# Scores computed once, exponentials turned unscaled, division after the product with v

### What is the reference?

```python
q, k, v = proj(Wq, bq), proj(Wk, bk), proj(Wv, bv)      # 16 x 8 heads x 512 x 32
scores = einsum('bhqd,bhkd->bhqk', q, k) / sqrt(32)
mask = adj + eye(n) > 0
scores = where(mask[:, None], scores, -inf)
attn = softmax(scores, axis=-1)
out = einsum('bhqk,bhkd->bhqd', attn, v)                # back to 16 x 512 x 256
h = x + out @ Wo.T + bo
x1 = (h - mu) * rsqrt(var + eps) * gamma + beta
feat = x1 @ fc_w.T + fc_b
logits = (feat @ q_w + q_b) + (feat @ k_w + k_b).T
masked = leaky_relu(logits + (1 - adj) * -1e9)
result = softmax(masked) @ feat + x1
```

### What does the change do?

The scores are made once, 128 queries by 512 keys, with 96 rows of contraction. VectorE adds the mask and takes the row minimum (the weights of q carry the negated scale), and ScalarE takes exp(minimum - score) with the row's sum. TensorE turns each tile of exponentials in four transposes, two steps later; ScalarE copies 17 of 32 turned tiles out of PSUM and VectorE 15. The product with v runs for 256 queries at a time, four times per batch, on unscaled exponentials. The reciprocals of the sums are widened on GpSimd, turned by TensorE, copied by ScalarE and multiplied in by VectorE as the product leaves its bank. The duplicate scores, the placed maxima, the turned masks, the padded q, the sums on GpSimd and by the ones matmul, and the large reciprocals are gone. Scores have two banks, turned exponentials two, the product one, and three are shared by a table. Every piece has a step of its own in a table for each engine, counted from its batch's first tile.

```diff
-POS = NG * NT * GH
-DVE_MASKED = (12, 14, 15, 26, 29)
-LEAD = 21
+TURN = 2
+ROOM = 3
+SCORED = 2
+TURNED = 2
+SHARED = 3
+DVE_COPIED = (0, 3, 10, 11, 12, 13, 20, 21, 22, 23, 24, 25, 26, 29, 31)
+PE_AT = {
+    "at3": 64, "et1": 64, "k1": 1, "rb1": 35, "pv3": 35, "at0": 68, "at1": 70, "op1": 40, "op0": 42, "v0": 11, "v1": 13,
+    "xt1": -19, "xt0": -18, "pv0": 14, "ht0": 48, "ht1": 48, "k0": -15, "fc1": 50, "fc0": 50, "kb": 52, "rb0": 20,
+    "q0": -10, "pv1": 25, "q1": -7, "et2": 59, "pv2": 28, "et3": 60, "at2": 61, "et0": 62}
...
+def tile(s):
+
+    return s // (TILES // NG), s // 2 % GH, 2 * (s // (TILES // PAIRS) % 2) + s % 2
...
+            def times_v(k, b):
...
+                for kt in range(NT):
                     for i in range(GH):
                         o = g * P + i * DH
+                        last = nc.tensor.matmul(o_bank[i * DH:(i + 1) * DH, 2 * half * P:2 * (half + 1) * P], v[:, kt, o:o + DH],
+                                                e_t[:, k % 2, kt, i, :], start=(kt == 0), stop=(kt == NT - 1))
...
+            def spread_recip(g, b):
+                pe.wait_ge(pool_done.sem, pool_done.of(f"rx{g}", b))
+                pe.wait_ge(*bank_read(f"rb{g}", b))
...
+            def scores(s, b):
+                g, i, qt = tile(s)
+                if s % (TILES // NG) == 0:
+                    pe.wait_ge(stacked[g].sem, stacked[g].of(f"stack{g}", b))
+                u, earlier = ago(s, SCORED)
+                pe.wait_ge(exp_done.sem, exp_done.of(u, b + earlier))
+                nc.tensor.matmul(sm_bank[(TILES * b + s) % SCORED][:, :], q_stack[g][:, i, qt * P:(qt + 1) * P], k_stack[g][:, i, :],
+                                 start=True, stop=True).then_inc(sm_done.sem, 1)
+
+            def turn(u, b):
+                pe.wait_ge(exp_done.sem, exp_done.of(u, b))
+                w, earlier = ago(u, TURNED)
+                copied = dve_copied if w in DVE_COPIED else act_copied
+                pe.wait_ge(copied.sem, copied.of(w, b + earlier))
+                n = TILES * b + u
+                for c in range(NT):
+                    last = nc.tensor.transpose(et_bank[n % TURNED][:, c * P:(c + 1) * P], e[:, n % ROOM, c * P:(c + 1) * P], ident[:, :])
+                last.then_inc(turned.sem, 1)
...
+            def copy_turned(u, b):
+                act.wait_ge(turned.sem, turned.of(u, b))
...
+                nc.scalar.copy(turned_to(u), et_bank[(TILES * b + u) % TURNED][:, :].rearrange("p (c n) -> p c n", c=NT)).then_inc(act_copied.sem, 1)
+
+            def exponential(s, b):
+                u, earlier = ago(s, ROOM)
+                act.wait_ge(min_done.sem, min_done.of(s, b))
+                act.wait_ge(turned.sem, turned.of(u, b + earlier))
+                n = TILES * b + s
+                k, (g, i, qt) = n % ROOM, tile(s)
+                nc.scalar.activation(e[:, k, :], sm_bank[n % SCORED][:, :], ACT.Exp, scale=-1.0, bias=row_min[:, k:k + 1],
+                                     accum_out=row_sum[:, g, qt, i:i + 1]).then_inc(exp_done.sem, 1)
...
+            def masked_minima(s, b):
...
+                nc.vector.tensor_tensor_reduce(bank[:, :], bank[:, :], mask[b % 2][:, qt * N:(qt + 1) * N], 1.0, -LOWEST,
+                                               ALU.add, ALU.min, row_min[:, k:k + 1])\
+                    .then_inc(min_done.sem, 1)
...
+            def o_normal(g, b):
...
+                nc.vector.tensor_tensor(o_raw[g][:, :], o_bank[:, :], recip_wide[g][:, :], ALU.mult).then_inc(done, 1)
```

More of the change, by code:

```diff
@@ L44, with steps, due, ago @@
 STACK = 3 * DH
-DVE_MASKED = (12, 14, 15, 26, 29)
-LEAD = 21
-FIRST, LAST = -1, NB + 1
+TURN = 2
[4 more added lines that the diff above has]
+DVE_COPIED = (0, 3, 10, 11, 12, 13, 20, 21, 22, 23, 24, 25, 26, 29, 31)
+FIRST, LAST = -1, NB + 1
+PE_AT = {
[3 rows of a table added]
+ACT_AT = {
[4 rows of a table added]
+DVE_AT = {
[3 rows of a table added]
+POOL_AT = {
[4 rows of a table added]
+SP_AT = {
+    "store0": 66, "x_again": 13, "adj": -15, "stack0": -15, "x": -46, "adj_again": 21, "store1": 57, "stack1": -2}
+def steps(at):
+    return [(name, -(a // TILES)) for name, a in sorted(at.items(), key=lambda item: item[1] % TILES)]
+def due(at, name, s, t):
+    b = t - at[name] // TILES
+    return b if at[name] % TILES == s and 0 <= b < NB else None
+def ago(s, n):
+    return (s - n) % TILES, (s - n) // TILES
 def on(t, off):
     return 0 <= t + off < NB
+def tile(s):
+    return s // (TILES // NG), s // 2 % GH, 2 * (s // (TILES // PAIRS) % 2) + s % 2
 class Signal:
@@ L64, in __init__, with of, all @@
         assert len(self.place) == len(steps)
-    def after(self, step, t):
+    def of(self, step, b):
         last = self.place[step]
+        t = b - self.offs[last]
         return self.by * sum(min(max(t + off + (n <= last), 0), NB) for n, off in enumerate(self.offs))
-PE_STEPS = [
[6 rows of a table removed]
-OFF = {name: off for _, name, off in PE_STEPS}
-FILLS = [name for _, name, _ in PE_STEPS if not name.startswith("pv")]
+    def all(self, name, b):
+        return max(self.of(step, b) for step in self.place if step[:-1] == name and step[-1].isdigit())
+FILLS = [name for name, _ in steps(PE_AT) if not name.startswith("pv") and name not in ("at1", "at3")]
+BANK = {
+    "at2": 2, "k1": 0, "v0": 0, "op0": 1, "op1": 2, "v1": 0, "xt0": 0, "xt1": 1, "q0": 0, "ht0": 2, "ht1": 1, "k0": 0,
+    "fc0": 0, "fc1": 1, "kb": 2, "q1": 0, "et0": 0, "et1": 1, "at0": 0, "et2": 2, "et3": 1, "rb0": 0, "rb1": 1}
+BANK["at1"], BANK["at3"] = BANK["at0"], BANK["at2"]
 READ_BY = {
@@ L223, in build @@
-        max_placed = [Signal(sem(f"max_placed{g}"), [("max", 1 - g)], 16) for g in range(NG)]
-        stored = [Signal(sem(f"stored{i}"), [("out", -2)], 16) for i in range(2)]
+        shared = [pb(f"shared{i}") for i in range(SHARED)]
+        bank_of = {name: shared[n] for name, n in BANK.items()}
+        tiles = [(s, 0) for s in range(TILES)]
+        sm_done = Signal(sem("sm_done"), tiles)
+        min_done = Signal(sem("min_done"), tiles)
+        exp_done = Signal(sem("exp_done"), tiles)
@@ new lines, in build @@
+        turned_tiles = [ago(s, TURN) for s in range(TILES)]
+        turned = Signal(sem("turned"), turned_tiles)
+        act_copied = Signal(sem("act_copied"), [u for u in turned_tiles if u[0] not in DVE_COPIED])
+        dve_copied = Signal(sem("dve_copied"), [u for u in turned_tiles if u[0] in DVE_COPIED])
+        pe_done = Signal(sem("pe_done"), steps(PE_AT))
+        act_done = Signal(sem("act_done"), steps(ACT_AT))
+        dve_done = Signal(sem("dve_done"), steps(DVE_AT))
+        pool_done = Signal(sem("pool_done"), steps(POOL_AT))
@@ new lines, in build @@
+        made = {"act": act_done, "dve": dve_done}
+        loads = steps(SP_AT)
+        adj_loaded = Signal(sem("adj_loaded"), [step for step in loads if step[0] in ("adj", "adj_again")], 16)
+        x_loaded = Signal(sem("x_loaded"), [step for step in loads if step[0] == "x"], 16)
+        h_loaded = Signal(sem("h_loaded"), [step for step in loads if step[0] == "x_again"], 16)
+        stacked = [Signal(sem(f"stacked{g}"), [step for step in loads if step[0] == f"stack{g}"], 16 * 6) for g in range(NG)]
@@ new lines, in store, with iteration @@
+            def store(half, b):
+                sp.wait_ge(dve_done.sem, dve_done.of(f"fin{half}", b))
+                c = 2 * half
+                sp.dma_start(rows(out, b, c, c + 2), h[b % 2][:, c:c + 2, :]).then_inc(stored[half].sem, 16)
+            def iteration(t):
+                for s in range(TILES):
+                    if (b := due(SP_AT, "store0", s, t)) is not None:
+                        store(0, b)
+                    if (b := due(SP_AT, "x_again", s, t)) is not None:
+                        for half in range(2):
+                            sp.wait_ge(stored[half].sem, stored[half].of(f"store{half}", b - 2))
+                        sp.dma_start(h[b % 2][:, :, :], rows(x, b)).then_inc(h_loaded.sem, 16)
+                    if (b := due(SP_AT, "adj", s, t)) is not None and b > 0:
+                        sp.wait_ge(dve_done.sem, max(dve_done.all("mask", b - 1), dve_done.all("l_max", b - 2)))
+                        sp.dma_start(adj_in[:, :, :], rows(adj, b)).then_inc(adj_loaded.sem, 16)
+                    if (b := due(SP_AT, "stack0", s, t)) is not None:
+                        stack(0, b)
+                    if (b := due(SP_AT, "x", s, t)) is not None and b > 0:
+                        sp.wait_ge(pe_done.sem, pe_done.all("xt", b - 1))
+                        sp.dma_start(x_in[:, :, :], rows(x, b)).then_inc(x_loaded.sem, 16)
+                    if (b := due(SP_AT, "adj_again", s, t)) is not None:
+                        sp.wait_ge(dve_done.sem, max(dve_done.all("mask", min(b + 1, NB - 1)), dve_done.all("l_max", b - 1)))
+                        sp.dma_start(adj_in[:, :, :], rows(adj, b)).then_inc(adj_loaded.sem, 16)
+                    if (b := due(SP_AT, "store1", s, t)) is not None:
```

(214 more changed lines are left out.)

982 lines of the change are left out of this document (351 added, 631 removed), and 30 rows, old and new, of tables (ACT_AT, ACT_STEPS, DVE_AT, DVE_STEPS).

### What did one profiled run look like?

The page is one execution under the profiler, slowest core; times in us unless marked ns, Lnnn a source line. Parts: engine busy times, 40 slices in busy tenths (PEclk is TensorE's granted clock), DMA queues, the critical chain, the costliest instruction groups (busy, mean ns, idle before and its releaser), DMA issues. The chain is left out here.

```text
span 1104.8 us, 16668 instructions
## 1 busy us (share of the span) xinstructions
PE 1021.8 (92%) x5720; PEld 649.2 (59%) x5720; DVE 782.6 (71%) x1945; ACT 622.8 (56%) x1180; POOL 722.8 (65%) x415
## 2 busy tenths in 40 slices
PE   5789899999999999999999998999999999999866
PEld 4445565656656565665666564666656566665454
DVE  4667777877767787777778777777767767775432
ACT  2145466565646557575655657564555746566633
POOL 3056787675667667666777766576766657778740
PEclk9899999999999999999999999999989999999978
DMA  5677827576564667667374767646366663745010
GB/s 133 106 123 145 133 73 143 102 144 96 113 116 89 135 113 144 96 121 127 102 134 83 153 115 137 103 103 119 79 141 105 136 108 99 135 76 90 29 48 28
DMA packets 81571, 120.89 MB, mean 109 GB/s; under 512 B 9296, under 2 KB 36432, under 8 KB 81488
## 3 DMA queue, kind: packets, MB, share of 16 engines
q1 hardware_dynamic: 81488, 119.84, 56.8%
HBM read 52.44 MB, written 8.39 MB: 55 GB/s over the span
## 5 line engine op out<-in xcount | busy, mean ns | idle before, releaser
L708 ACT ACTIVATE e<-st_bank 128x512 f32<-128x512 f32 x512 | 307.4, 602 | 404.1 <-PE st_bank L526 223.5
L928 DVE CUSTOM_DVE_ANT_0 sm_bank<-sm_bank,masks 128x512 f32<-128x512 f32 x512 | 354.1, 693 | 155.3 <-PE sm_bank L534 152.2
L1009 POOL TENSOR_TENSOR e_sum<-e_sum,e 128x1024 f32<-128x1024 f32 x128 | 303.7, 2385 | 49.8 <-ACT e L708 49.8
L534 PE MATMUL sm_bank<-kt_hi,q_pad 128*128 128x512 f32 x512 | 281.9, 552 | 32.9 <-issue 28.0
L524 PE MATMUL st_bank<-q_stack,k_stack 97*128 97x512 f32 x432 | 197.7, 458 | 3.8 <-ACT e L708 3.0
L1009 POOL TENSOR_TENSOR e_sum<-e 128x1024 f32<-128x1024 f32 x64 | 152.2, 2378 | 67.9 <-ACT e L708 61.1
L526 PE MATMUL st_bank<-mask_t,ident_b 128*128 128x512 bf16 x432 | 169.2, 392 | 0.0
L524 PEld LDWEIGHTS st_bank<-q_stack,k_stack 97*128 97x128 f32 x432 | 81.5, 189 | 111.5 <-ACT e L708 103.3
L462 PE MATMUL o_bank<-e,v 128*32 128x512 f32 x1024 | 136.4, 605 | 0.7 <-ACT e L708 0.7
L505 PE MATMUL shared<-feat,z 128*128 128x256 f32 x512 | 134.5, 412 | 1.4 <-ACT z L651 1.4
L534 PEld LDWEIGHTS sm_bank<-kt_hi,q_pad 128*128 128x128 f32 x512 | 103.2, 202 | 44.5 <-issue 31.8
(11 more groups left out here) (131 smaller groups left out, 1836.7 us busy)
## 6 DMA issues: line engine op xcount, KB each, us to landing
adj_in<-in_adj SPq DMA_DIRECT2D x32, 1024.0 KB, 7.8
q_stack<-qt_hi SPq DMA_DIRECT2D x64, 256.0 KB, 9.7
k_stack<-kt_hi SPq DMA_DIRECT2D x64, 256.0 KB, 8.8
x_in<-in_x SPq DMA_DIRECT2D x16, 512.0 KB, 10.4
q_pad<-qt_hi SPq DMA_DIRECT2D x128, 64.0 KB, 7.7
q_stack<-qt_lo SPq DMA_DIRECT2D x32, 256.0 KB, 8.6
k_stack<-kt_lo SPq DMA_DIRECT2D x32, 256.0 KB, 11.9
h<-in_x SPq DMA_DIRECT2D x16, 512.0 KB, 3.8
```

The costliest lines, as they stand in the source:

```text
L534: nc.tensor.matmul(sm_bank[s % 2][:, :], q_pad[j // GH][:, j % GH, qt * P:(qt + 1) * P], kt_hi[j // GH][:, :], start=True, stop=True).then ...
L708: nc.scalar.activation(e[:, kt, i, :], st_bank[s % 2][:, :], ACT.Exp, scale=SCALE)\
L928: nc.vector.tensor_tensor_reduce(sm_bank[s % 2][:, :], sm_bank[s % 2][:, :], mask[nxt if off else par][:, qt * N:(qt + 1) * N], 1.0, LOWES ...
L1009: nc.gpsimd.tensor_tensor(e_sum[:, pair, :], a, b, ALU.add).then_inc(pool_done.sem, 1)
```

### What were the times without the change?

| | |
|---|---|
| time, median of 3 runs | 1103.16 us (1094.05 to 1104.35) |
| profiled execution | 1106.9 us, span 1104.8 us |
| PE busy | 1021.8 us, 92% |
| weight loads (PEld) | 649.2 us, 59% |
| DVE busy | 782.6 us, 71% |
| ACT busy | 622.8 us, 56% |
| POOL busy | 722.8 us, 65% |
| granted TensorE clock, mean | 0.971 |

### Did it help?

Run time went down by 7.4%.

The changed kernel takes 1019.39 us (1012.73 to 1022.96, 4 runs) against 1101.55 us for the kernel before in the same session: ratio 0.926, 95% interval 0.919 to 0.933, so 7.4% faster. The forecast was 1082 us, 1045 to 1130.

The account below looks back on a forecast made before the run. The prediction took TensorE to bound the kernel where the change acts. It summed 42 us to the first exponential, 16 batches of 62 us and a 50 us tail to 1084 us, and forecast 1082 us, range 1045 to 1130 us.

Parts of the forecast that it names:

- That TensorE's work falls by about 1 us or not at all: TensorE per batch: removed matmuls and added transposes nearly balance, so its work falls by about 1 us or not at all.
- The 136 new transposes: TensorE per batch: 128 transposes of exponentials and 8 of reciprocals are added, costing 16 to 17.7 us.
- The 59 removed matmuls (maxima and mask additions) at 0.23 us each, 13.6 us: TensorE per batch: 32 matmuls for the maxima and 27 mask additions go, 0.23 us each, saving 13.6 us.
- The column sums, turned masks and turned maxima: TensorE per batch: dropping the column sums and the turned masks was estimated to save 3.5 us.
- That queued work on VectorE and ScalarE costs TensorE one or two us a batch: Middle batches: other work queued on VectorE and ScalarE, with 17 added ScalarE copies, costs TensorE one or two us per batch.
- The chain from a score matmul's start to the end of its exponential's second instruction: Score tiles on two banks: matmul, masked minimum and exponential take some 2.3 us for two tiles, against 3.8 us at the old pace.
- That the old layout's 62 us is what TensorE's busy share says: Kernel before, middle stretch: TensorE, busy 934 of 971 us, bounds the batches of about 61.9 us.
- The ends, about 21 us: Before the first exponential and after the last: first exponential near 42 instead of 54.3 us, tail about 50 for 59 us.
- The rival, 1132 us with TensorE at 90%: ScalarE and VectorE hold back the score banks, a batch takes 65 us, total 1132 us; slower by over 1%: chance 0.25.

### Why was the prediction wrong?

Main cause, measured: in the changed kernel TensorE has 4.0 us less to do per batch (busy 57.1 us of a 57.5 us batch, against 61.1 of 62.3), because turning the exponentials costs it less than the maxima, mask additions and column sums did; and waits for other engines cost it no more than before, 1.0 us per batch against 1.5 us at full granted clock. That TensorE's work sets the pace in this layout shows where work was added: four matmuls more at each turn of the reciprocals were 35 us of work, and the span grew by 34.0 us. A batch fell from 61.9 to 57.4 us on average, 72.3 of the 88.9 us that the span lost, some 1 us per batch of it by a higher granted clock. The prediction had the direction right and the place wrong: it put the gain at the ends and left the batch at 62 us.

- *That TensorE's work falls by about 1 us or not at all.* This is the term that failed: it fell by 4.0 us. The 136 new transposes were priced at 0.12 to 0.13 us each, 16 to 17.7 us per batch, from one group of eight in the kernel before that lasts 1.04 us. But that length includes the whole duration of the last transpose, and the next instruction starts before it ends, 0.79 us after the first of the eight:

```profile
608.93 1.04 PE L399 MATMUL shared<-ident,x_in 128*128 128x128 f32 x8
609.72 0.48 PE L524 MATMUL st_bank<-q_stack,k_stack 97*128 97x512 f32 x1
```

That is 0.10 us each, 13.4 us for 136. In the changed kernel a group of four takes 0.36 us from start to start at best and 0.40 us on average at full granted clock, and all turning takes 13.6 us per batch there (13.9 us over the whole middle). With every tile turned twice TensorE was busy 13.4 us longer per batch, 0.105 us for each transpose added. The Trainium skill, "TensorE: Matmul & The Clock Gate", Part 4 (PE-mode transpose), gives about 275 ns for a 128 x 128 bf16 transpose in one kernel's context. The f32 transposes of this trace last as long (273 ns mean), but inside a group they start 0.11 us apart.
- *The 59 removed matmuls (maxima and mask additions) at 0.23 us each, 13.6 us.* Also too small: 15.2 us measured at full granted clock, 0.26 us each. The 0.23 us were the pitch of two of the same kind in a row; the average from start to start counts the changes between kinds too. The column sums, turned masks and turned maxima were priced well (3.5 us; 3.1 measured). Outside the sum stood 0.5 us that the product with v saves in four blocks instead of eight, and 1.0 us that everything else takes more.
- *That queued work on VectorE and ScalarE costs TensorE one or two us a batch.* Wrong. TensorE's idle time fell from 2.4 to 1.6 us per batch, and its waits for the exponentials come to 6.4 us in the whole run. The chain from a score matmul's start to the end of its exponential's second instruction was foreseen at 2.3 us; it took 2.4 us at the median, against 3.65 us for two tiles on average. It reached 4.3 us at the longest, so the room was enough on average and not for every tile. With 28 of 32 copies on ScalarE, busy 93% of a batch, the batch still grew by only 1.2 us.
- *That the old layout's 62 us is what TensorE's busy share says.* This was assumed, in reading 934 busy us of 971 as the bound. It was not the whole bound. Leaving out the column sums, some 25 us of TensorE, left the old kernel at a ratio of 1.006, and leaving out the mask additions, 88 to 104 us, gave 22 us. The saved time turned into waits for the normalised rows (6.9 to 19.6 us in all, 0.86 us in nearly every batch) and for the padded q (28.0 to 45.8 us), and in the second case also into a lower granted clock. The old layout had chains that just fitted under TensorE's work. In the changed kernel added work was paid in full: four matmuls put back ahead of each turn of the reciprocals, 32 groups, cost 34 to 41 us for 35 us of work. That removed work would be saved in full there was not tried, and its wait for the stacked operands, about 1 us in every batch, speaks against it.
- *The ends, about 21 us.* Nearly right in sum: 16.6 us, but by two misses that partly cancel, 5.0 us in the ramp (12 forecast) and 11.6 us in the tail (9 forecast). In the ramp the first score tile still waits for the stacked operands by DMA (11.4 us), and the granted clock was at the lower level, 0.50, from 20.0 to 50.7 us, against 0.78 in the kernel before. How the two share in the miss is not shown.
- *The rival, 1132 us with TensorE at 90%.* It did not come about: ScalarE at 79% held the score banks for 6.4 us in all. TensorE can be held back in this layout, though by another engine: with GpSimd's additions back in front of its short tasks it was busy 84% of a stretch in the middle (60.8 of 72 us), and the kernel took 1227 us.

The Trainium skill, "Perfetto Trace Analysis", Optimization Strategies, advises keeping the matmul engine as highly used as correctness permits and, when it idles, working on the engines that block it. The kernel before meets the first half, TensorE busy 934 of 971 us; yet with the column sums left out, and again with the mask additions left out, its time hardly fell, because chains of other engines stood directly behind TensorE.

What stays open is how much of the 4.0 us the old placement would have let through if only that work were cut. The two runs with work left out (1.006, and 22 us for 88 to 104 us) suggest a small part; it was not tried.

### What carries over to other kernels?

In the changed kernel, TensorE busy 98% of the middle batches, added work was paid in full; but the 96% of the kernel before did not mean that removed work is saved. Leave one piece out and see which wait appears before pricing a saving at its full length. Price short matmuls and transposes by start-to-start distances within a run like the planned one, never by the length of a group, which contains the last one's full duration. Before fearing a tighter chain between engines, compare its length with the time that the bounding engine leaves for it; here 2.4 us under 3.65 us cost next to nothing.

### What was not expected of the hardware?

- Four f32 transposes of 128 x 128 start 0.11 us apart, and the next instruction starts 0.03 us after the last of them, so four take 0.36 us and with a score matmul 0.67 us. Four more in the same group cost 0.42 us.
- The granted clock was not the same in all kernels: 0.99 over 13 batches of the kernel before, 0.97 with its mask additions left out, and 1.00 in the changed kernel (over the whole spans of before and after it was 0.971 and 0.970). The kernel with more waits in the middle had the lower clock there. In those batches of the kernel before it fell to the lower level six times (first at 244.6 us), each time during a wait of TensorE of 1.6 to 2.7 us or less than 1 us after it; waits of 1.7 us (to 180.6 us) and 3.0 us (to 690.0 us) brought no fall. In the changed kernel it fell twice, at 214.5 and 682.2 us, 0.5 and 1.5 us after waits of 1.9 and 1.8 us.
- GpSimd's additions of 128 x 1024 took 2.38 us with two different operands in the kernel before and 1.89 us with one operand read twice, and in the changed kernel neither VectorE's minimum nor ScalarE's exponential got longer beside them (699 and 693 ns, against 699 and 694 ns).
